# Two heads' scores moved into the maxima's banks, and a softmax normalisation done wholly on VectorE

**Trace summary.** How to read it: one execution, slowest core, us unless ns; L and a number is a source line. 1 busy time by engine, 2 the same in 40 slices (tenths; PEclk the granted TensorE clock), 3 DMA queues, 4 the chain that set the end, 5 groups by cost and what they waited for, 6 DMA issues and landing times.

```text
span 208.2 us, 3133 instructions
## 1 busy us (share of the span) xinstructions
PE 192.4 (92%) x1193; PEld 123.6 (59%) x1193; DVE 95.7 (46%) x254; ACT 71.2 (34%) x157; POOL 29.0 (14%) x57
## 2 busy tenths in 40 slices
PE   7999979979899999989989979999989899999983
PEld 2569357645346777645458546766645578586551
DVE  4544556443744966433330452632325443275352
ACT  2235005651032225651356013334441044054630
POOL 7830286089000000000000000000000000000000
PEclk9999799999999999999999999999999999999999
DMA  5999959914400430000000005200000036400001
GB/s 147 268 246 180 230 155 279 271 7 63 99 2 3 121 106 0 3 0 0 0 3 0 0 2 166 61 3 0 3 0 0 3 90 180 109 3 0 2 0 38
DMA packets 11390, 14.79 MB, mean 71 GB/s; under 512 B 3296, under 2 KB 8704, under 8 KB 11360
## 3 DMA queue, kind: packets, MB, share of 16 engines
q1 hardware_dynamic: 7680, 12.17, 24.0%
q0 software_dynamic: 3248, 2.04, 5.9%
q10 hardware_dynamic: 448, 0.39, 0.6%
HBM read 8.03 MB, written 0.20 MB: 40 GB/s over the span
## 4 chain that ended last, share of the span: by engine, by line
PE 79%; DVE 7%; ACT 6%; DMA 3%; issue 2%; POOL 0%; DVEq 0%; ACTq 0%; POOLq 0%
PE PC L909 12%; PE RING L788 10%; PE RING L886 7%; PE PB L923 5%; PE RING L887 5%; PE RING L843 4%; DMA QS<-RL 3%; PE PB L788 3%; ACT PR L488 3%; PE PB L806 3%; PE RING L1006 3%; PE RING L1090 3%; PE PA L1096 2%; PE PC L806 2%; PE PB L843 2%; PE RING L1008 2%
## 5 line engine op out<-in xcount | busy, mean ns | idle before, releaser
L788 PE MATMUL RING<-WARM 128*128 128x512 bf16 x163 | 42.9, 398 | 1.3 <-POOL WARM L321 1.3
L488 ACT ACTIVATE PR<-RING 128x512 f32<-128x512 f32 x48 | 27.9, 595 | 22.1 <-PE RING L887 21.4
L909 PE MATMUL PC<-PR,VX 128*32 128x256 f32 x192 | 25.4, 385 | 4.3 <-ACT PR L488 4.3
L886 PE MATMUL RING<-QS,KS 128*128 128x256 f32 x96 | 27.0, 309 | 0.2
L788 PEld LDWEIGHTS RING<-WARM 128*128 128x128 bf16 x163 | 15.5, 103 | 18.3 <-issue 3.2
L887 PE MATMUL RING<-MT,SELM 128*128 128x256 f32 x96 | 24.4, 281 | 0.0
L701 DVE TENSOR_REDUCE NM<-RING 128x2 fp32r<-128x512 f32 (+1 forms) x32 | 20.6, 654 | 7.3 <-PE RING L843 7.0
L886 PEld LDWEIGHTS RING<-QS,KS 128*128 128x128 f32 x96 | 18.0, 188 | 8.7 <-issue 6.3
L701 DVE TENSOR_REDUCE NM<-PB 128x2 fp32r<-128x512 f32 (+1 forms) x16 | 10.5, 657 | 16.7 <-PE PB L843 16.7
L887 PEld LDWEIGHTS RING<-MT,SELM 128*128 128x128 f32 x96 | 18.1, 189 | 0.0
L909 PEld LDWEIGHTS PC<-PR,VX 128*32 128x32 f32 x192 | 9.1, 109 | 12.9 <-ACT PR L488 6.5
(11 more groups left out here) (165 smaller groups left out, 278.2 us busy)
## 6 DMA issues: line engine op xcount, KB each, us to landing
WQKV<-in_w SPq DMA_DIRECT2D x2, 576.0 KB, 7.8
WO<-in_wo SPq DMA_DIRECT2D x4, 288.0 KB, 9.6
QS<-QHL SPq DMA_DIRECT2D x6, 192.0 KB, 5.8
W<-in_ff SPq DMA_DIRECT2D x2, 576.0 KB, 7.8
WQKV<-in_w SPq DMA_DIRECT2D x2, 432.0 KB, 6.8
KS<-in_hot POOLq DMA_DIRECT2D x4, 192.0 KB, 9.8
KS<-KH SPq DMA_DIRECT2D x4, 192.0 KB, 5.6
QS<-RH SPq DMA_DIRECT2D x4, 192.0 KB, 4.6
```

The costliest lines, as they stand in the source:

```text
L488: A(PR[:, h % NPR, :], slot("e", l, h)[:, :], ACT.Exp).then_inc(sem("probs"), 1)
L788: M(bank, WARM[:, 0:P], WARM[:, :], start=True, stop=True)
L886: M(dst, KS[:, h, KEY0 + k * P:KEY0 + (k + 1) * P], QS[l % 2][:, h, :], start=True, stop=False)
L909: ins = M(columns(h), VX[:, k, h, :], PR[:, h % NPR, k * T:(k + 1) * T], start=(k == 0), stop=(k == 1 and l != 2))
```

**Timings so far.**

- median of the timed runs: 210.98 us
- the profiled execution: 209.97 us
- its span, first to last instruction: 208.2 us
- mean granted clock of TensorE in it: 0.991
- busy: TensorE, VectorE, ScalarE, GpSimd: 92%, 46%, 34%, 14%
- TensorE in the chain that ended last: 79%

**Task.**

```python
x = x + L0(gn(x))   # 12-head attention, relative position bias from q
x = x + L1(gn(x))   # transformer block: layer norm, rotary attention, feed-forward 768
x = x + L2(gn(x))   # 7x7 neighbourhood attention with 16 register tokens
x = x + L3(gn(x))   # as L0
```

```python
q, k, v = split(x @ qkv_w + qkv_b)
attn = softmax(q @ k.T * 16**-0.5 + bias)      # bias or mask by layer
out = (attn @ v) @ proj_w + proj_b
```

**Patch.** Heads 8 and 9 (`AFTER_MAXIMA`) leave the ring: their scores go to `RING00` and `RING01`, two of the banks of the maxima, after a wait for the layer's twelve maxima. Their exponentials read from there. In TensorE's order scores 8 and 9 follow score 7 directly, then come values 6, in layer 2 the third register scores, scores 10 and 11, and values 8 and 10. The third register exponential moves from ahead of head 8 to ahead of head 10. The next layer's first warming products, which write `RING00`, wait for probabilities 9 in place of the maxima.

The shuffle, ScalarE's `recip` and the Newton step go. In their place VectorE transposes `PC`'s 32x32 blocks (tokens onto the partitions, a head's 32 rows onto the free axis), takes the reciprocal of the one column that holds the sum, multiplies the block by it, and transposes back into `O`. The seven warming products ahead of the third output projection go.

```diff
-        D = [sb(f"D{i}", [P, T]) for i in range(2)]
-        LD = [sb(f"LD{i}", [P, T]) for i in range(2)]
-        RD = [sb(f"RD{i}", [P, T]) for i in range(2)]
+        TURNED_U = sb("TURNED_U", [P, T // 32, 32])
+        TURNED_O = sb("TURNED_O", [P, T // 32, 32])
+        RD = sb("RD", [P, T // 32, 1])
...
-                if l == 2 and h in (EARLY, GH, 2 * GH):
+                if l == 2 and h in (EARLY, GH, NH - 2):
                     found.append(("r", l, h // GH))
-                found.append(("e", l, h))
+                if h not in AFTER_MAXIMA:
+                    found.append(("e", l, h))
...
+        def exponents(l, h):
+
+            return RINGS[0][h % 2] if h in AFTER_MAXIMA else slot("e", l, h)
...
-                A(PR[:, h % NPR, :], slot("e", l, h)[:, :], ACT.Exp).then_inc(sem("probs"), 1)
+                A(PR[:, h % NPR, :], exponents(l, h)[:, :], ACT.Exp).then_inc(sem("probs"), 1)
...
-            def recip(l, g):
-
-                act.wait_ge(*upto("sums", l, g + 1))
-                if g >= 2:
-                    act.wait_ge(*upto("o", l, g - 1))
-                link(A(LD[g % 2][:, :], D[g % 2][:, :], ACT.Ln))
-                A(RD[g % 2][:, :], LD[g % 2][:, :], ACT.Exp, scale=-1.0).then_inc(sem("rd"), 1)
...
-                    if h == GH + 2:
-                        recip(l, 0)
-                    if h == 2 * GH + 1:
-                        recip(l, 1)
-                recip(l, 2)
...
-            def row_sums(l, g):
+            def normalised(l, g):
 
                 dve.wait_ge(*upto("pv", l, GH * (g + 1)))
-                if g >= 2:
-                    dve.wait_ge(*upto("o", l, g - 1))
-                V.stream_shuffle(D[g % 2][:, :], PC[g % 2][:, 0:T], [HD] * 32).then_inc(sem("sums"), 1)
-
-            def normalised(l, g):
-
-                dve.wait_ge(*upto("rd", l, g + 1))
-                link(V.scalar_tensor_tensor(out=LD[g % 2][:, :], in0=D[g % 2][:, :], scalar=-1.0,
-                                            in1=RD[g % 2][:, :], op0=ALU.mult, op1=ALU.mult))
-                link(V.scalar_tensor_tensor(out=LD[g % 2][:, :], in0=LD[g % 2][:, :], scalar=2.0,
-                                            in1=RD[g % 2][:, :], op0=ALU.add, op1=ALU.mult))
-                V.tensor_tensor(O[g][:, :], LD[g % 2][:, :], PC[g % 2][:, 0:T], ALU.mult).then_inc(sem("o"), 1)
+                link(V.transpose(TURNED_U[:, :, :].rearrange("p b r -> p (b r)"), PC[g % 2][:, 0:T]))
+                link(V.reciprocal(RD[:, :, :], TURNED_U[:, :, HD:HD + 1]))
+                link(V.tensor_tensor(TURNED_O[:, :, :], TURNED_U[:, :, :], RD[:, :, :].to_broadcast([P, T // 32, 32]),
+                                     ALU.mult))
+                V.transpose(O[g][:, :], TURNED_O[:, :, :].rearrange("p b r -> p (b r)")).then_inc(sem("o"), 1)
...
-                s = take("e", l, h)
+                if h in AFTER_MAXIMA:
+                    pe.wait_ge(*upto("max", l, NH))
+                    s = exponents(l, h)
+                else:
+                    s = take("e", l, h)
...
-                    pe.wait_ge(*upto("max", l - 1, NH))
+                    pe.wait_ge(*upto("probs", l - 1, max(AFTER_MAXIMA) + 1))
...
                 scores(l, 7)
+                scores(l, 8)
+                scores(l, 9)
+                values(l, 6)
                 if l == 2:
                     reg_scores(l, 2)
-                scores(l, 8)
-                values(l, 6)
-                scores(l, 9)
                 scores(l, 10)
+                scores(l, 11)
                 values(l, 8)
-                scores(l, 11)
                 values(l, 10)
                 out_project(l, 0)
                 out_project(l, 1)
-                keep_warm(take_free(l), 7)
                 out_project(l, 2)
```

More of the change, by code:

```diff
@@ L29 @@
 EARLY = 2
+AFTER_MAXIMA = (8, 9)
 NREG = 16
@@ L234, in build @@
             "v psum": 1, "k stack": 3 * 16, "max psum": NH, "max": NH, "v": 2, "early psum": 1, "early": 1, "mt psum": NG, "mt": NG,
-            "scores": NH, "probs": NH, "pv": NH, "sums": NG, "rd": NG, "o": NG, "y psum": 1}.items()}
+            "scores": NH, "probs": NH, "pv": NH, "o": NG, "y psum": 1}.items()}
         signals |= {name: {l: NC for l in range(LAYERS)} for name in ("kh", "kl")}
@@ L755, in _ @@
                 for g in range(NG):
-                    row_sums(l, g)
                     normalised(l, g)
@@ L953, in layer_norm @@
                 keep_warm(free, 16)
-            def take_free(l):
-                pe.wait_ge(*upto("probs", l, NH - 1))
-                return slot("e", l, NH - 2)[:, :]
             pe.wait_ge(sem("warm"), 1)
```

**After the run.** The kernel now needs 6.3% less time.

The changed kernel takes 198.89 us, the median of 11 runs (196.98 to 200.75), against 211.73 us, the median of 10 runs of the kernel before beside it (209.96 to 213.46). The ratio is 0.937, with a 95% interval from 0.932 to 0.941: faster by 12.8 us. The profiled execution took 198.89 us with a span of 197.1.

The account below looks back on a forecast made before the run. The prediction took a chain of TensorE work to bound the kernel, with stops before value products and warming products at layer ends. Savings of 5.96 and 5.76, 11.7 together, from 210.98 gave 199.3 us, range 197.8 to 203.0.

Parts of the forecast that it names:

- Both stops named ahead: TensorE waiting for exponentials before value products, 1.1 us together in layer 3, and seven warming products before the third projection, 1.51 us.
- part 1: New order of scores and values with heads 8 and 9 in the maxima's banks: saves 5.96 us over four layers.
- values 8 and 10 are 1.97: Last two pairs of value products before the first output projection, layers 0, 1 and 3: 1.97 us in the new order.
- 1.42 for each of three value pairs: Layer 2: each pair of value products with its register products takes 1.42 us, within a new total of 8.04.
- the tie that was priced at nothing: Layer 2: score 11 waits for the register scores' exponential, both due about together; priced at nothing, at most 0.3 us.
- S: Time from score 7 to the first output projection: forecast 5.72 us, and 8.04 in layer 2.
- Part 2: Last group's normalisation on VectorE and seven warming products removed at each layer's end: saves 1.44 per layer, 5.76 us.
- R: Time from the first output projection to VectorE taking the projection's result: forecast to fall from 4.38 to 2.94 us.
- Slow transpositions: Rival: a VectorE transposition takes 1.25 us, the normalisation chain 3.2, the kernel 205.7 us; chance 0.07.
- Part 1 empty: Rival: the new order gives nothing, as ScalarE sets the pace or banks are not free early; 205.2 us, chance 0.04.
- The clock: Rival: without seven warming products per layer TensorE's clock falls to 1.2 GHz at layer ends; 222 us, chance 0.05.
- The single dip in layer 3: One brief fall of TensorE's clock, as in layer 0, slowing warming products: about 1 us, allowed for in the range.

Follow-up runs that it names:

- fifth run: Changed kernel with TensorE's old order of scores and values, heads 8 and 9 still in the maxima's banks: 206.55 us.
- third: Changed kernel with the seven warming products put back ahead of the third output projection: 203.64 us.
- fourth: Kernel before with the new order and banks, old normalisation through ScalarE, and the seven warming products removed: 204.92 us.
- seventh runs: Changed kernel with the first VectorE transposition done twice in each layer's last group: 200.98 us, a single run.
- first run: Kernel before with only the new order and banks, keeping the old normalisation and the seven warming products: 206.73 us.

**Why the prediction was right, and where it was not.**

**The time.** 199.3 was forecast and 198.89 measured, inside the range; the gain was put at 11.7 us and measures 12.8 (medians of ten and eleven runs). That the time came out closer than the gain is luck: its base was 0.75 too low, as said below.

**What bounds the kernel.** Both stops named ahead are where the time was: the waits on ScalarE come back with the old order (fifth run), and the end of a layer is set by what stands between the second and third projection (third, fourth and seventh runs). But the condition of part 1, that no stop is left, did not hold. The prediction gave probabilities 11 a cover of 0.29, ready at 4.45 after score 7 and wanted at 4.74. They were ready at 4.49, and values 10 took them at 4.53: ScalarE still sets when the last value products start.

**Part 1, mis-sized: 5.96 forecast, 7.28 measured.** The step that failed is the length of the new order, "values 8 and 10 are 1.97" and, in layer 2, two of the "1.42 for each of three value pairs". Everything up to there fits: scores 7 to 9 were put at 1.62 and took 1.63, values 6 0.99 and 0.99, scores 10 and 11 1.14 and 1.16. But values 8 and 10, now directly behind one another, took 1.74 (188.98 to 190.72): values 10 had their 0.99 to the projection, and values 8 only 0.75 before values 10 began. In layer 2 these two pairs with their register products took 2.18 (145.59 to 147.77) where 2.84 was put, which is most of the way from 8.04 to 7.32; values 6 and the register scores took 2.30 (142.06 to 144.36) for 2.44, and scores 10 and 11 took 1.23, 0.09 over their 1.14, as score 11 waited for the register scores' exponential (until 144.86), the tie that was priced at nothing. 3 x 0.2 + 0.7 makes the 1.3.

Durations had been read from rows in which a pair of values is followed by a score or a projection; put side by side, products that fill different quarters of the columns overlap. How early values 10 could have started beside values 8 is not shown, as their exponential held them. The Trainium skill, TensorE: Matmul & The Clock Gate, section Part 3: Packing small matmuls — row/col tiling, says that products in different tiles of the array run at the same time; the register scores at 142.53, ahead of value products at 142.73, agree.

**ScalarE's relief, undervalued.** The prediction noted that the reciprocals leave ScalarE's queue and priced that at nothing. It is worth 0.6 a layer (0.4 in layer 2), but only with the new order: in the first run the second reciprocal stands in front of exponential 10, and with it of exponential 11, which sets S. As both parts came in one change, the sum did not suffer.

**Part 2, right: 5.76 forecast, 5.64 measured.** The chain was put at 1.59 and took 1.63 (190.87 to 192.50), R at 2.94 and took 2.97. The transposition costs 0.446, what the shuffle costs, and the reciprocal 0.204 against 0.19. The estimate of 0.62 for a transposition, twice the figure of the Trainium skill, VectorE: DVE Perf Modes, section The three transpose paths, is refuted by that row. The reciprocal took 0.05 more than the small operation of the earlier trace rows; the estimate of 0.07 by the same page, section Walkthrough: the 8-slice pipeline in each mode, is near that, but no run shows the iterating itself.

**The rivals.** Slow transpositions: the row of 0.446 ends it. Part 1 empty: S ends it. The clock: not at the layers' ends, by the profiles, and no loss in the means of 14 and 18 runs. The single dip in layer 3, which the range allowed for at 1 us, cost 1.6 in the profiled execution and none in the next.

**The base.** The forecast subtracts from 210.98, the median of two runs; ten runs gave 211.73. The profiled execution of before, 209.97, was as short as the shortest of these (209.96), so spans of single executions compare 11.1 where medians give 12.8. The low base hid 0.75 of the 1.1 us by which the gain was put too low.

**What to carry to other kernels.**

Lay a new order out product by product from start-to-start intervals, but check which neighbours it creates: products that were never adjacent may overlap, and the sum of the products is then too long. Ask again, too, which wait ends last: in this kernel the exponential of head 11 sets S, so what would have to come earlier next is score 11, which no run here tried. Warming products that cover a wait cost little until the wait is gone (0.32 us a layer here); shorten the wait first, then remove them, and leave those that stand in idle time. When one change moves work off an engine and another tightens the schedule around it, test each alone: here 2.1 of 12.9 us came with neither part alone.

**What the runs showed of the hardware that was not expected.**

A 128x256 fp32 transposition on VectorE took 446 ns from PSUM and 446 ns from SBUF, no dearer than the shuffle. TensorE's granted clock fell while it was issuing products without a gap: 38 products of 48 columns in 164 to 166 us at 1.00, then 0.61. The same code dipped in one execution and not in the next.
